# First aggregation by destination tiles, in two rounded products, with the mask behind the first norm

## The diff under test

It has three parts.

The first layer's products are by destination tiles. ScalarE splits tile d + 1 just ahead of its copies of tile d, and makes all the copies of turned blocks itself, two for each tile. TensorE turns tile d, then multiplies for tile d - 1. Turned tiles use banks 5 and 6 in turn and bank 7 for the last block.

On the fast branch each fp32 product becomes two in fp32r: the counts (exact) by `xl_high`, and by `xl_low`. ScalarE writes `xl_high` beside `xl` in `linear_out`, with a pair of ones (258 columns). VectorE subtracts it from `xl` (`lower_half`), three tiles after the third group of one-hots and two behind `pairs_ready`. The buffers lie in `parts` and `rounded`.

Self loops and mask (`mask_out`) go from before the first norm to behind it and behind the small copy of `half_end`. The steps on first edges (`first_edges`) go from there to between the last two `take_sums`. The degrees are copied once, not tile by tile. The diff, cut to its core (the declarations of semaphores and some context left out):

```diff
+        held = parts[:, :, :, :].rearrange("p r b f -> p (r b f)")
+        adjT_r = held[:, 0:NT * N]
+        h0 = NT * N + 1
+        h1 = h0 + NT * (D + 2)
+        xl_high = held[:, h0:h1].rearrange("p (b f) -> p b f", b=NT)
+        xl_low = [held[:, h1 + b * D:h1 + (b + 1) * D] for b in range(2)]
+        xl_low += [rounded[:, b + 1, :] for b in range(2, NT)]
...
@@ -309,16 +315,7 @@
...
         def turn_bank(d):
 
-            return (5, 6, 0, 1, 2)[d]
-
-        def turned_out(engine_copy, d):
-
-            return engine_copy(adjT_by[0:NP, 0:NT - 1, d * NP:(d + 1) * NP],
-                               ps[0:NP, turn_bank(d), 0:(NT - 1) * NP].rearrange("p (s d) -> p s d", d=NP))
-
-        def last_turned_out(engine_copy):
-
-            return engine_copy(adjT_by[0:NP, NT - 1, (NT - 1) * NP:N], ps[0:NP, 3, 0:NP])
+            return 5 + d % 2
...
@@ -543,6 +540,9 @@
             def linear_out(b):
                 act.wait_ge(lin_done, b + 1)
                 copy(xl[0:NP, b, 0:D], ps[0:NP, lin_bank(b), 0:D]).then_inc(lin_read, 1)
+                if b == 0:
+                    copy(xl_high[0:NP, :, D:D + 2], ones[0:NP, 0:2 * NT].rearrange("p (b c) -> p b c", b=NT))
+                copy(xl_high[0:NP, b, 0:D], ps[0:NP, lin_bank(b), 0:D]).then_inc(lin_high, 1)
                 copy(xr[0:NP, b, :], ps[0:NP, lin_bank(b), D:2 * D]).then_inc(lin_read, 1)
...
+            def split_counts(b):
+
+                nc.scalar.activation(adj[0:NP, b, LOWER:N], ps[0:NP, b, 0:UPPER], ACT.Relu, bias=below[0:NP, :],
+                                     scale=1.0 / HEAVY).then_inc(adj_copied_a, 1)
+                copy(adj[0:NP, b, 0:LOWER], ps[0:NP, b, 0:LOWER]).then_inc(adj_copied_a, 1)
...
@@ -597,11 +599,17 @@
...
-                for d in (1, 3):
-                    act.wait_ge(adjT_done, d + 1)
-                    turned_out(copy, d).then_inc(adjT_copied_a, 1)
-                act.wait_ge(adjT_done, 2 + NT)
-                last_turned_out(copy).then_inc(adjT_copied_a, 1)
+                for d in range(NT):
+                    if fast:
+                        if d == 0:
+                            split_counts(0)
+                        if d + 1 < NT:
+                            split_counts(d + 1)
+                    to = (adjT_r if fast else adjT).rearrange("p (s d) -> p s d", s=NT)[0:NP, :, d * NP:(d + 1) * NP]
+                    act.wait_ge(adjT_done, 2 * d + 1)
+                    copy(to[:, 0:NT - 1, :], ps[0:NP, turn_bank(d), 0:FULL].rearrange("p (s d) -> p s d", d=NP))
+                    act.wait_ge(adjT_done, 2 * d + 2)
+                    copy(to[:, NT - 1, :], ps[0:NP, 7, 0:NP]).then_inc(adjT_copied, 1)
...
@@ -850,6 +858,13 @@
                         read_list(lo, REST_CHUNK, rest_read)
                         dve.wait_ge(rest_read, 2 * c + 2)
 
+                def lower_half(b):
+
+                    dve.wait_ge(lin_read, 2 * b + 1)
+                    dve.wait_ge(lin_high, b + 1)
+                    V.tensor_tensor(xl_low[b][0:NP, :], xl[0:NP, b, 0:D], xl_high[0:NP, b, 0:D].bitcast(f32),
+                                    ALU.subtract).then_inc(lin_low, 1)
...
@@ -877,6 +892,9 @@
                     for g in range(1, FAST_GROUPS + 1):
                         use, j = divmod(g - 1, GROUPS)
                         hots(g, j, use or None)
+                        if g == GROUPS:
+                            for b in range(NT - 2):
+                                lower_half(b)
...
                     settle()
                     V.tensor_copy(t_odd[:, :], pair_odd[:, :]).then_inc(pairs_ready, 1)
+                    for b in range(NT - 2, NT):
+                        lower_half(b)
...
@@ -911,19 +931,15 @@
...
-                for d in (0, 2, 4):
-                    dve.wait_ge(adjT_done, d + 1)
-                    turned_out(V.tensor_copy, d).then_inc(adjT_copied_v, 1)
-                dve.wait_ge(adjT_done, 1 + NT)
-                V.tensor_copy(adjT_by[0:NP, NT - 1, 0:FULL], ps[0:NP, 7, 0:FULL]).then_inc(adjT_copied_v, 1)
-
-                dve.wait_ge(adjT_done, 2 + NT)
-                for b in range(NT):
-                    blk = adj[0:NP, b, b * NP:(b + 1) * NP]
-                    step(V.tensor_tensor(blk, blk, ident[0:NP, 0:NP], ALU.add))
-                dve.wait_ge(adj_copied_a, 2 * NT)
-                settle()
-                step(V.tensor_scalar(mask[0:NP, :, 0:N], adj[0:NP, :, 0:N], 0.0, NEG, ALU.is_equal, ALU.mult))
+                def mask_out():
+
+                    dve.wait_ge(adjT_done, 2 * NT)
+                    dve.wait_ge(adj_copied_a, 2 * NT)
+                    for b in range(NT):
+                        blk = adj[0:NP, b, b * NP:(b + 1) * NP]
+                        step(V.tensor_tensor(blk, blk, ident[0:NP, 0:NP], ALU.add))
+                    settle()
+                    step(V.tensor_scalar(mask[0:NP, :, 0:N], adj[0:NP, :, 0:N], 0.0, NEG, ALU.is_equal, ALU.mult))
...
-                    V.tensor_copy(deg[0:NP, b:b + 1], ps[0:NP, b, D:D + 1])
...
+                step(V.tensor_copy(deg[0:NP, :], ps[0:NP, 0:NT, D]))
...
@@ -989,6 +1005,10 @@
                     dve.wait_ge(ends_done, 1)
                     end = ps[0:NP, 6, 0:NT]
                     V.tensor_copy(half_end[0:NP, :], end).then_inc(ends_read, 1)
+                mask_out()
+
+                def first_edges():
+
                     dve.wait_ge(ends_read, 1)
...
-                    step(V.tensor_tensor(adjT[0:NP, at:at + NP], adjT[0:NP, at:at + NP], ident[0:NP, 0:NP], ALU.add))
+                    own = adjT_r[0:NP, at:at + NP] if fast else adjT[0:NP, at:at + NP]
+                    step(V.tensor_tensor(own, own.bitcast(f32), ident[0:NP, 0:NP], ALU.add))
...
+                    counts = adjT_r.bitcast(f32) if fast else adjT
+                    V.scalar_tensor_tensor(above[i % MET], above[i % MET], 1.0, counts[0:NP, s * N:(s + 1) * N],
...
@@ -1075,6 +1097,8 @@
                     if i >= 2 * NT and i % NT == 1:
                         take_sums(i // NT - 2)
                 take_sums(H - 2)
+                if fast:
+                    first_edges()
                 take_sums(H - 1)
...
@@ -1361,29 +1385,39 @@
...
-                def turn_adj(d, s):
-
-                    bank, at = (turn_bank(d), s * NP) if s < NT - 1 else (7, d * NP) if d < NT - 1 else (3, 0)
-                    return nc.tensor.transpose(ps[0:NP, bank, at:at + NP], adj[0:NP, d, s * NP:(s + 1) * NP], ident[0:NP, 0:NP])
-
-                pe.wait_ge(lin_read, 2 * NT)
-                for d in range(NT):
+                def turn_adj(d):
+
                     pe.wait_ge(adj_copied_v, d + 1)
                     pe.wait_ge(adj_copied_a, 2 * d + 2)
                     for t in range(NT - 1):
-                        last = turn_adj(d, t)
+                        last = nc.tensor.transpose(ps[0:NP, turn_bank(d), t * NP:(t + 1) * NP], adj[0:NP, d, t * NP:(t + 1) * NP],
+                                                   ident[0:NP, 0:NP])
                     last.then_inc(adjT_done, 1)
-                for d in range(NT - 1):
-                    last = turn_adj(d, NT - 1)
-                last.then_inc(adjT_done, 1)
-                turn_adj(NT - 1, NT - 1).then_inc(adjT_done, 1)
-                pe.wait_ge(adjT_copied_v, 4)
-                pe.wait_ge(adjT_copied_a, 3)
-                for b in range(NT):
+                    if d >= 1:
+                        pe.wait_ge(adjT_copied, d)
+                    nc.tensor.transpose(ps[0:NP, 7, 0:NP], adj[0:NP, d, FULL:N], ident[0:NP, 0:NP]).then_inc(adjT_done, 1)
+
+                def aggregate(b):
+
+                    pe.wait_ge(adjT_copied, b + 1)
                     for s in range(NT):
                         at = (s * NT + b) * NP
-                        last = mm(ps[0:NP, b, 0:D + 1], adjT[0:NP, at:at + NP], xl[0:NP, s, :], s == 0, s == NT - 1)
+                        if fast:
+                            mm(ps[0:NP, b, 0:D + 2], adjT_r[0:NP, at:at + NP], xl_high[0:NP, s, :], s == 0, False)
+                            last = mm(ps[0:NP, b, 0:D], adjT_r[0:NP, at:at + NP], xl_low[s][0:NP, :], False, s == NT - 1)
+                        else:
+                            last = mm(ps[0:NP, b, 0:D + 1], adjT[0:NP, at:at + NP], xl[0:NP, s, :], s == 0, s == NT - 1)
                     last.then_inc(agg_done, 1)
+
+                pe.wait_ge(lin_read, 2 * NT)
+                if fast:
+                    pe.wait_ge(lin_high, NT)
+                    pe.wait_ge(lin_low, NT)
+                for d in range(NT):
+                    turn_adj(d)
+                    if d >= 1:
+                        aggregate(d - 1)
+                aggregate(NT - 1)
```

More of the change, by code:

```diff
@@ L583, in act_layers @@
                     act.wait_ge(adj_done, 1)
-                    for b in range(NT):
-                        nc.scalar.activation(adj[0:NP, b, LOWER:N], ps[0:NP, b, 0:UPPER], ACT.Relu, bias=below[0:NP, :],
```

(2 more changed lines are left out.)

7 lines of the change are left out of this document (2 added, 5 removed).

## What the kernel has to compute

```python
messages = x[src]
sums = jax.ops.segment_sum(messages, dst, num_segments=N_NODES)
counts = jax.ops.segment_sum(jnp.ones_like(dst, dtype=x.dtype), dst, num_segments=N_NODES)
aggr = sums / jnp.maximum(counts, 1.0)[:, None]
out = aggr @ W_l.T + x @ W_r.T + b_r
```

## Where the time went without the edit

| | us |
|---|---|
| three runs | 508.63, 513.32, 514.98 |
| median | 513.32 |
| the profiled execution | 509.31 |
| its span from the first to the last instruction | 507.6 |

### One profiled run, no edit

The page is one execution under the profiler, slowest core; times in us unless marked ns, Lnnn a source line. Parts: engine busy times, 40 slices in busy tenths (PEclk is TensorE's granted clock), DMA queues, the critical chain, the costliest instruction groups (busy, mean ns, idle before and its releaser), DMA issues.

```text
span 507.6 us, 5548 instructions
## 1 busy us (share of the span) xinstructions
PE 395.9 (78%) x1437; PEld 216.9 (43%) x1438; DVE 300.0 (59%) x618; ACT 201.4 (40%) x494; POOL 234.4 (46%) x255
## 2 busy tenths in 40 slices
PE   5938756996797689698888949888998898999830
PEld 3514223866742234354344425443543344447530
DVE  4668998778989794544334324344445744345426
ACT  3537994135698106533333313333343233103310
POOL 5255670033000031756656757656666666637040
PEclk9959999999599879899889989889999899999985
DMA  7931220000000004656666666656666666620001
GB/s 164 222 84 40 63 62 8 1 0 2 1 0 1 1 0 142 195 164 182 176 179 190 184 175 183 182 163 187 177 185 178 173 183 184 206 84 1 1 6 52
DMA packets 23498, 55.58 MB, mean 110 GB/s; under 512 B 5491, under 2 KB 10679, under 8 KB 23465
## 3 DMA queue, kind: packets, MB, share of 16 engines
q0 software_dynamic: 15344, 47.56, 33.7%
q1 hardware_dynamic: 6790, 6.38, 5.3%
q10 hardware_dynamic: 1330, 1.23, 0.9%
HBM read 52.74 MB, written 2.40 MB: 109 GB/s over the span
## 4 chain that ended last, share of the span: by engine, by line
PE 55%; DVE 18%; issue 9%; ACT 7%; SPq 4%; DMA 2%; another core or an unknown queue 2%; POOL 2%; ACTq 0%; DVEq 0%; POOLq 0%
PE ps L1218 51%; DVE arena L862 5%; PE ps L1476 2%; DVE arena L857 2%; SPq L367 1%; DVE x L1021 1%; ACT hot L686 1%; DVE stats L934 1%; ACT arena L522 1%; PE ps L1367 1%; POOL al_g L502 1%; DVE q_sb L1046 1%; ACT xT L522 1%; ACT hotT L522 1%
## 5 line engine op out<-in xcount | busy, mean ns | idle before, releaser
L1127 DVE TENSOR_TENSOR arena<-arena,ps 128x1024 f32<-128x1024 f32 x83 | 100.6, 1220 | 137.8 <-PE ps L1218 79.1
L1218 PE MATMUL ps<-arena,hot 128*128 128x512 f32 x332 | 172.4, 646 | 0.0
L471 POOL DMA_INDIRECT arena<-q_table,t_even x83 | 79.3, 956 | 68.4 <-remote 21.2
L471 POOL DMA_INDIRECT arena<-q_table,t_odd x83 | 79.2, 954 | 25.3 <-issue 25.3
L1218 PE MATMUL ps<-parts,hotT 125*128 x166 | 89.4, 622 | 0.4 <-issue 0.4
L1218 PEld LDWEIGHTS ps<-arena,hot 128*128 128x128 f32 x332 | 60.3, 201 | 50.6 <-issue 45.3
L686 ACT ACTIVATE hot<-h_sb,ones 128x128 fp32r<-128x128 f32 x83 | 33.2, 400 | 121.3 <-PE ps L1218 69.6
L1218 PEld LDWEIGHTS ps<-parts,hotT 125*128 125x128 f32 x166 | 33.7, 205 | 42.9 <-issue 42.9
L1218 PE MATMUL ps<-arena 128*128 128x376 f16 (+1 forms) x178 | 33.1, 327 | 22.7 <-DMA arena<-hot_table,t_even 9.4
L1476 PE MATMUL ps<-ident_r,hot 128*128 128x128 f32 x83 | 20.0, 241 | 36.3 <-issue 23.1
L436 POOL DMA_INDIRECT arena<-hot_table,t_even x28 | 31.2, 1115 | 27.0 <-DMA hot_table<-x 11.4
(11 more groups left out here) (237 smaller groups left out, 530.7 us busy)
## 6 DMA issues: line engine op xcount, KB each, us to landing
arena<-q_table,t_even POOLq DMA_INDIRECT x83
arena<-q_table,t_odd POOLq DMA_INDIRECT x83
q_table<-q_sb SPq DMA_DIRECT2D x5, 224.0 KB
w_sb<-in_L_gnn_W SPq DMA_DIRECT2D x1, 1024.0 KB, 10.8
x<-in_x ACTq DMA_DIRECT2D x1, 560.0 KB
out<-x SPq DMA_DIRECT2D x5, 112.0 KB
w_sb<-in_L_gnn_W SPq DMA_DIRECT2D x1, 512.0 KB, 10.9
arena<-hot_table,t_even POOLq DMA_INDIRECT x28
```

The lines of the kernel that those rows point to most:

```text
L471: pool.indirect_dma_start(to, None, q_dram[:, :], bass.IndirectOffsetOnAxis(ap=index, axis=0)).then_inc(done, 16)
L1127: V.tensor_tensor(both, both, ps[:, 5 + i % 2, :].unsqueeze(1).to_broadcast([128, 2, HID]), ALU.max).then_inc(maxed, 1)
L1218: return nc.tensor.matmul(o, a, b, start=start, stop=stop, skip_group_check=True)
```

## A guess before measuring

Layer 0's aggregation on TensorE was taken as the bound; -4.6 + 0.05 + 0.5 = -4.1 us. From the profiled 509.31 that gives 505.2, from the median 509.2, from the middle 507.2; 508 was said, 8 in 10 between 502.5 and 513.

## Measured

Faster: a run takes 0.83% less time than it did.

Twenty executions of either kernel: before 513.34 us in the median (508.63 to 515.36), changed 508.61 (504.60 to 511.55). The measured ratio is 0.9917, 95% interval 0.9896 to 0.9938, which is 4.3 us less (3.2 to 5.3); the two medians lie 4.7 apart, inside that interval. The profiled execution of the changed kernel took 506.92 us, its span is 505.2 against 507.6.

A forecast was written before the change was run, and what follows sets the result against it.

The forecast's parts named there:

- the sum: All terms together: -4.6 + 0.05 + 0.5 = -4.1 us, with the 0.28 of ScalarE's added copy inside the -4.6.
- Products: Layer 0's aggregation: 50 rounded products replace 25 fp32 ones, 0.123 us each at full clock, 0.246 at half.
- The end of the aggregation: VectorE's first norm step of the last tile at 98.2 in place of 102.83, 0.3 behind TensorE: 4.6 us saved.
- The start: Ahead of the aggregation, ScalarE's high copy of the last linear tile delays one-hot group 4: 0.28 us (0 to 0.6).
- The one copy of degrees: At the norm, one copy of all degrees in place of five costs 0.05 us.
- The mask: VectorE's mask, moved behind the norm, is done before the first masked maximum: slack 1.0 us, cost 0.
- The first edges: Twelve VectorE instructions moved between the last two readings of sums: 0.5 us (0 to 0.8); GpSimd's gathers cost 0.
- That the clock doesn't fall: TensorE keeps full clock at 88 us, since products stand among the transposes: -5.7 us, 506.4; chance 0.17.
- The second rival: Layer 1's half-clock stretches move too: gain to -5.9 us, about 506, chance 0.14; or loss, 510, chance 0.08.
- That rounded products cost as fp32 ones: In layer 0's aggregation rounded products take the fp32 price, 0.217 us each: 512.8 us; chance 0.03.
- that the clock stays down: TensorE at half clock through aggregation and filler: +4.4 + 0.5 us, 517; chance 0.05.
- The mask on the path: Mask and self loops make VectorE over 1.0 us later than 114.4: costs 1 us or so, 509; chance 0.06.

The follow-up runs named there:

- kernel with four moves: Changed kernel with the last tile's split earlier, five fillers, its high copy later, first edges in two parts: 505.97 us, ratio 0.9870 against the kernel before.

## Afterwards

### Why the prediction was right, and where its steps failed

508 was foretold and 508.61 measured; the sum was -4.1 us, measured were -4.3. The mechanism held: the rounded products and the order shorten the aggregation by the size foretold, and mask and first edges stay cheap. That single terms came out so close is in part luck, for errors of opposite sign met. 508 stood for 512.1 without the change, and 513.34 was measured; and the range's lower arm, "-6.3", follows from no rival (the largest gain among them was -5.9, both gains together -7.5). Step by step, with the clock falling at 88 in both kernels as the forecast had it:

- **Products.** 0.12 us each at full clock, as taken. At half clock 0.21 (89.39, 89.60, 89.81, ... in the timeline), not 0.246. The clock was at 0.50 from 88.3 to 91.4, as said. TensorE was through at 97.45 and not 97.92, because five turns were priced too high as well: 0.46 at full clock (92.79 to 93.25) and 0.91 at half (90.46 to 91.37), not 0.75 and 1.14. So TensorE needs 1.74 a tile, not 1.98. The first product came 0.33 later than 87.9.
- **The end of the aggregation.** The step that VectorE's own work of 1.34 a tile fits in TensorE's 1.98 failed. The average fits (1.24 in 1.74); the order of the queue doesn't: VectorE could not touch tile 0 before it had rounded tile 4, and then had five tiles to do at 1.24. The last norm step came 0.93 behind TensorE's last product and not 0.3, and still at 98.38 where 98.2 was foretold, since TensorE was through 0.47 early. That is luck. That ScalarE is not the bound was wrong for the same reason: its copy of tile 2, which waited for TensorE, held the split of tile 4. The gain of the stage is 5.0 (18.36 less 13.36), foretold 4.9.
- **The start.** The last high copy was put at 0.28. VectorE's group 5 of one-hots starts 4.17 us behind group 4 in the changed kernel (51.51 and 47.34), 3.89 before (50.92 and 47.03) and 3.90 with that copy moved (kernel with four moves). 0.28, on the path. It is not the same in every execution: in the second profile of the changed kernel it was 4.75 (51.56 and 46.81), with the clock at 0.50 from 50.2 on.
- **The one copy of degrees.** From the last norm step to layer 1's first product 5.34 against 5.29: 0.05.
- **The mask.** The first self-loop addition waits for GpSimd, as taken: with GpSimd's addition moved, the five take 1.08. The Trainium skill's rule (SBUF — State Buffer, "Who interferes with whom") says that a VectorE instruction with two SBUF inputs contends with a GpSimd one that reads SBUF, and the trace agrees, with 3.06 and 1.08 us. Slack was 1.4, not 1.0.
- **The first edges.** 0.5 foretold, 0.47 and 0.45 measured. The step that moving GpSimd's five gathers costs nothing failed: one of the five instructions of the norm's last step took 0.61 us in place of 0.41 beside them, and the last gather's issue 2.40 in place of 1.22. The Trainium skill, SBUF — State Buffer, "SBUF: two separate sides", warns of something near it: while VectorE runs an operation that takes both port pairs, GpSimd is locked out and can't write a DMA's descriptors. Here it was VectorE that was held in the norm's step, and the slow issue (170.88 to 173.28) stood beside two VectorE instructions with two SBUF inputs (L1107 and L1109). Which ports they took no run shows. With the gathers some 6 us earlier, in the kernel with four moves (158.33 to 165.64), both are gone. At the loop's first maximum the 0.2 is no longer seen: 42.68 us behind the last sums, 42.72 before.
- **The sum.** -5.0 + 0.28 + 0.05 + 0.45 + 0.2 = -4.0 with the clock down at 88 in both kernels, -5.83 in place of -5.0 with the clock up in both. Timed: -4.3 and, on another chip, -5.3 of 513 by the ratio (-5.1 by the medians).
- **The rivals.** That the clock doesn't fall had 0.17. It was the wrong question: that the change has a hand in it is not shown. Of six profiles of the two kernels three showed the fall, and five of the edited ones that begin alike (first turn, then products, no fillers) did not. The step that the clock fell at 88.0 and would again, since TensorE has the same there, took one execution's clock for a property of the kernel; it held in two of three. Where it doesn't fall, 1.4 us are gained in the stage (13.36 less 11.96), not 1.6, since VectorE then sets the end. The second rival, half-clock stretches of layer 1 that move, looked true in the first pair of profiles (2.0 us) and is refuted as an effect of the change by the repeated profiles of before. That rounded products cost as fp32 ones and that the clock stays down are refuted. The mask on the path is refuted for this order, and shown for the other one.

What stays open is the edge loop. At its first maximum the changed kernel leads by 5.1 us in the mean of three profiles each, and the loop took 249.8 against 246.0. Most of that is within the scatter of three. But 1.3 us of it repeat: from the first pair of gathers on GpSimd to the ninth it is 24.66, 24.72 and 24.69 us in the three profiles of the changed kernel, and 23.43, 23.41 and 23.40 before. The clock goes with it. Windows of before, then of the changed kernel:

```profile
211.00:217.50 6.50, 5.72 (x13) 3.30 (x14) 3.58 (x3) 3.95 (x14) 3.78 (x4) 0.50 0.73 211
217.70:221.00 3.30, 3.30 (x11) 1.70 (x11) 1.22 (x1) 1.02 (x4) 1.87 (x2) 1.00 0.22 46
```

```profile
204.50:214.50 10.00, 9.01 (x19) 5.06 (x20) 3.75 (x4) 5.38 (x18) 5.03 (x6) 0.50 0.55 159
```

The half-clock stretch at the start of the loop lasts 6.8 us before (210.8 to 217.6 in the first profile) and 10.2 in the changed kernel (204.4 to 214.6), three times each. Of the other eight profiles the one with the mask before the norm has 10.2 and 24.7 us, and the seven others, all with faster products or the new order, have 6.8 and 23.4 to 23.9. So the length of the stretch, and not the change as such, goes with the 1.3 us. What decides the length no run shows. An estimate from the timed runs bounds the loop's part: of the lead of 5.1 us at its start 4.3 (3.2 to 5.3) are left at the end, so it gives back no more than some 2 us in the mean.

### What to carry to other kernels

When a stage is interleaved by tiles, compare not only the work per tile of each engine but the order in its queue: the last tile's preparation must stand ahead of anything that waits for an earlier tile's result. Work that was hidden behind a slow engine has to be looked for again once that engine is faster (the mask's old place cost nothing before, and makes the changed kernel some 9 us slower: ratio 1.0092 against 0.9917, each on its own chip). And a granted clock read in one profile is one draw: profile the kernel before more than once before a gain or a loss in a stage is put down to a change.

### What the runs showed of the hardware

- The same instructions at the same distances (1.61 us idle, ten turned blocks with 0.28 us of idle time ahead of the last, ten products) had the granted clock fall to 0.50 at 88 in two executions of the changed kernel and keep 1.00 in the third; over the transposes of before it fell in one of three. The Trainium skill, TensorE: Matmul & The Clock Gate, "Part 1: The HAM clock gate (the "warmup" mystery)", says that the chip's look at the activity is not tied to the kernel's start, so that the number of slow products differs between runs. That a fall as a whole comes and goes fits it, but no run here shows that this is the cause.
- A rounded product (125x125 weights, 256 or 258 columns) is one record of 0.118 us at full and 0.21 at half clock; an fp32 one is two records of 0.217.
- Fourteen fillers, 3.2 us, did not carry the clock over 5.12 us of idle time behind them: it fell 2.2 us into that time, and 20 products took 6.46 in place of 4.69. In the changed kernel, where TensorE's next work follows 0.1 to 0.3 us behind them, it stayed at 1.00.
- The same half-clock stretch can repeat closely: at the start of the edge loop it came in all fourteen profiles, 6.8 us long in ten and 10.2 in four, and the ninth pair of gathers came 23.4 to 23.9 and 24.7 us behind the first.
- Beside GpSimd's indirect gathers one of five VectorE instructions of 125x256 (SBUF to SBUF) took 0.61 us in place of 0.41, and the five 1.91 in place of 1.71. The 1.91 came in all nine profiles that have the gathers there, and in none of the five others.
